# Ternary feed-forward: ScalarE instead of VectorE scales and rounds the x rows

## The edit

VectorE no longer scales and rounds the x rows. ScalarE does it in place, with one activation (scale by the row's step, add the constant). In ScalarE's list the new stage stands behind the rounding of the h rows of the step's own item and ahead of the copy of that item's turned h, and it works on the item three ahead. Who raises the semaphore that TensorE waits for changes with it.

```diff
@@ VectorE @@
-            start_counts(dve, rounded[0])
...
-            def round_row(i, item, x):
-                dve.wait_ge(steps_made[i][item.seq], item.this)
-                dve.tensor_scalar(x, x, steps[i][item.seq][:], ROUND, ALU.mult, ALU.add)\
-                    .then_inc(rounded[i][item.seq], 1)
-
...
                 largest(0, item, xn[seq][:])
-                round_row(0, item, xn[seq][:])
@@ ScalarE @@
-            start_counts(act, rounded[1])
+            start_counts(act, rounded)
...
+            def round_x(item):
+                seq = item.seq
+                act.wait_ge(steps_made[0][seq], item.this)
+                act.activation(xn[seq][:], xn[seq][:], ACT.Identity, scale=steps[0][seq][:], bias=plus_round[:])\
+                    .then_inc(rounded[0][seq], 1)
...
-            pipeline((1, silu_of_gate), (2, copy_xqT), (0, round_h), (0, copy_hqT), (0, lead_wqkv))
+            pipeline((1, silu_of_gate), (2, copy_xqT), (0, round_h), (3, round_x), (0, copy_hqT), (0, lead_wqkv))
```

## The program it belongs to

```python
def _weight_quant(w):
    scale = 1.0 / jnp.clip(jnp.mean(jnp.abs(w)), 1e-05)
    return jnp.clip(jnp.round(w * scale), -1.0, 1.0) / scale      # in effect

def _act_quant(x):
    scale = 127.0 / jnp.clip(jnp.max(jnp.abs(x), axis=-1, keepdims=True), 1e-05)
    return jnp.clip(jnp.round(x * scale), -128.0, 127.0) / scale  # in effect

def _bitlinear(x, w):
    return jnp.einsum('bsi,oi->bso', _act_quant(x), _weight_quant(w))

xn = _layernorm(x)                                  # 256 columns
gate = jax.nn.silu(_bitlinear(xn, w_gate))          # 1024 columns
up = _bitlinear(xn, w_up)                           # 1024 columns
x = x + _bitlinear(gate * up, w_down)               # 256 columns
```

## The kernel as it stood

| | before |
|---|---|
| median of the runs | 3179.65 us |
| the profiled execution's own time | 3182.73 us |
| span of the profiled execution | 3180.8 us |
| busy, share of the span | PE 94%, DVE 70%, ACT 54%, POOL 41% |
| the stage of the change | 150 to 260 us of the span |

### Its profile

The page is one execution under the profiler, slowest core; times in us unless marked ns, Lnnn a source line. Parts: engine busy times, 40 slices in busy tenths (PEclk is TensorE's granted clock), DMA queues, the critical chain, the costliest instruction groups (busy, mean ns, idle before and its releaser), DMA issues.

```text
span 3180.8 us, 76739 instructions
## 1 busy us (share of the span) xinstructions
PE 2997.2 (94%) x31026; PEld 2619.2 (82%) x31034; DVE 2216.4 (70%) x3496; ACT 1726.3 (54%) x2719; POOL 1311.4 (41%) x1665
## 2 busy tenths in 40 slices
PE   7867969999999999999999999999999999999999
PEld 6646858888988888988888988879888889888889
DVE  6685757776577776677775677775777766777765
ACT  4565545555555555555555555555555555555554
POOL 1022344444344544254443345453345443444440
PEclk9998989999999999999999999999999999999999
DMA  3100010001110002110002200012100011100011
GB/s 135 40 2 6 16 52 21 21 18 54 54 48 20 19 21 64 42 50 20 19 20 75 61 21 21 19 40 62 54 20 18 22 53 54 49 20 18 22 35 51
DMA packets 84409, 115.78 MB, mean 36 GB/s; under 512 B 12876, under 2 KB 70746, under 8 KB 80730
## 3 DMA queue, kind: packets, MB, share of 16 engines
q1 hardware_dynamic: 71130, 67.98, 7.1%
q10 hardware_dynamic: 12928, 42.91, 5.2%
HBM read 55.93 MB, written 4.19 MB: 19 GB/s over the span
## 4 chain that ended last, share of the span: by engine, by line
PE 54%; DVE 16%; issue 6%; ACT 5%; POOL 3%; SPq 1%; DMA 1%; DVEq 0%; ACTq 0%; POOLq 0%
PE pair L1896 11%; DVE top L1452 7%; PE pair L2001 4%; DVE probs L1455 3%; DVE sums L1441 3%; PE pair L2003 3%; PE pair L2002 3%; PE pair L1953 3%; ACT probs L1710 3%; PE pair L1880 3%; PE pair L1882 3%; PE pair L1881 3%; PE pair L1937 3%; PE small L1902 3%; PE small L1904 3%
## 5 line engine op out<-in xcount | busy, mean ns | idle before, releaser
L1308 POOL TENSOR_TENSOR rot<-rot,sin_part 128x1024 f32<-128x1024 f32 x186 | 443.4, 2384 | 505.8 <-DVE rot L1426 505.8
L1710 ACT ACTIVATE probs<-probs 128x1024 f32<-128x1024 f32 x192 | 203.3, 1059 | 320.2 <-DVE probs L1455 320.2
L1315 POOL TENSOR_TENSOR rot<-rot,inverse 128x1024 f32<-128x1024 f32 x192 | 365.9, 1906 | 21.3 <-POOL rot L1308 0.4
L2001 PE MATMUL pair<-x_hi,w_hi 128*114 128x256 f32 (+1 forms) x1152 | 330.7, 287 | 6.7 <-DVE x_lo L1575 6.7
L2003 PE MATMUL pair<-x_hi,w_lo 128*114 128x256 f32 (+1 forms) x1152 | 325.3, 282 | 0.0
L2002 PE MATMUL pair<-x_lo,w_hi 128*114 128x256 f32 (+1 forms) x1152 | 324.3, 281 | 0.0
L1880 PE MATMUL pair<-wqkv_hi,x_hi 128*128 128x512 f32 x720 | 300.1, 417 | 2.4 <-DVE x_lo L1482 2.4
L1882 PE MATMUL pair<-wqkv_hi,x_lo 128*128 128x512 f32 x720 | 283.6, 394 | 0.0
L1881 PE MATMUL pair<-wqkv_lo,x_hi 128*128 128x512 f32 x720 | 281.6, 391 | 0.0
L1661 ACT ACTIVATE work<-pair 128x1024 f32<-128x1024 f32 x186 | 189.3, 1018 | 165.7 <-PE pair L1882 165.4
L1452 DVE TENSOR_REDUCE top<-pair 128x8 f32<-128x1024 f32 x192 | 234.2, 1220 | 54.7 <-PE pair L1938 54.7
(11 more groups left out here) (264 smaller groups left out, 9097.3 us busy)
## 6 DMA issues: line engine op xcount, KB each, us to landing
V<-V ACTq DMA_DIRECT2D x96, 260.0 KB, 2.9
probs<-in_attn_w SPq DMA_DIRECT2D x30, 512.0 KB, 3.6
fw<-in_ffn_w ACTq DMA_DIRECT2D x6, 2140.0 KB, 9.2
xs<-stream SPq DMA_DIRECT2D x192, 64.0 KB
xs<-stream SPq DMA_DIRECT2D x192, 63.5 KB
attn_rest<-in_attn_w SPq DMA_DIRECT2D x6, 1152.0 KB, 5.5
layer_tables<-in_rope SPq DMA_DIRECT2D x6, 1024.0 KB, 5.7
bit_raw<-in_bit_w SPq DMA_DIRECT2D x3, 1024.0 KB, 7.1
```

Source lines behind the costliest of these rows:

```text
L1308: pool.tensor_tensor(rot[i][:], rot[i][:], sin_part[i][:], ALU.add).then_inc(rotated[i][seq], 1)
L1315: pool.tensor_tensor(rot[i][:], rot[i][:], inv.to_broadcast([P, HEADS, HD]), ALU.mult)\
L2001: mm(out, w1_hi[:, c, at:at + n], x_hi[:, c, :, :], start=(c == 0), stop=False)
```

## Timing with the edit

New time over old: 1.0036, so close to no change.

The changed kernel takes 3191.28 us (median; 3189.28 to 3192.81) against 3179.83 us for the kernel before on the same chip: a ratio of 1.0036, 95% interval 1.0026 to 1.0047, or 11.45 us more. The profiled execution after took 3191.28 us, its span is 3189.4 us.

What follows compares the result with a forecast made beforehand. The prediction took a TensorE and ScalarE loop to bound the ternary feed-forward at 5.60 us per item. A new 6.2 us loop costs 6.5 us over twelve items, plus a few tenths at the start: 3186.6 us, range 3183.0 to 3191.5.

Steps and rivals of the forecast that it cites:

- a loop over TensorE and ScalarE: Ternary feed-forward: turning h, gate, up, down, turning and copying next x, rounding next h set the 5.60 us period, not VectorE.
- The time of 3175.4 us: Rival: VectorE's work sets the feed-forward period, so 0.35 us times 12 comes off; no separate chance given.
- the loop at 6.2 us: Feed-forward: add to steps 3.47, hand-over, x rounding, copy of h 1.12, down matmuls: 6.2 us per item against 5.60.
- the loss at 6.5 us: Twelve feed-forward items: seven times 0.6 and five times 0.45 us make 6.5; the start adds a few tenths.
- put at 0.45: ScalarE's rounding of x inside the new loop: about 0.45 us, estimated from the 0.47 us copy of 256 elements.
- seven and five: Of twelve items, five carry a ScalarE weight copy, already have a longer period and lose 0.45 us; seven lose 0.6.
- the clock: TensorE idles somewhat more per item; a granted clock below 1.00 would enlarge the loss, stretching the upper end; no size given.

## Review

### Why the prediction was right, and which term was too small

**What set the period before.** The prediction said that VectorE, though busy 54.16 of 60 us, does not set the 5.60 us per item, but a loop over TensorE and ScalarE does. The first half is shown: with the x rounding taken off VectorE and run on ScalarE behind the copy of the turned h, the plain items still take 5.60 us, and VectorE only idles more (0.63 or 0.64 us before each add in place of 0.23). The time of 3175.4 us, which would have followed had VectorE's work set the pace, did not come. The second half is read from the trace of the kernel before and has no run of its own: TensorE works without a wait from the turning of h to the next turned x, ScalarE copies that and rounds the next h, and TensorE waits for it.

```profile
205.59 1.09 PE L923 MATMUL bit_turned<-ident,bit_h 128*128 128x128 f32 x8 [1.69 <-ACT bit_h L862]
...
209.12 0.38 PE L904 MATMUL bit_low_bank<-ident,bit_xn 128*128 128x128 f32 x2
...
209.54 0.47 ACT L856 ACTIVATE bit_xqT<-bit_low_bank,bit_minus_round 128x256 bf16<-128x256 f32 x1 [0.70 <-PE bit_low_bank L904]
...
209.91 1.23 ACT L862 ACTIVATE bit_h<-bit_h,bit_plus_round,bit_steps 128x1024 f32<-128x1024 f32 x1
```

**The main cause.** ScalarE's list is run in order, and the new pass stands ahead of the copy of the turned h but waits for the steps of an x three items ahead, which VectorE makes only after the add, statistics, multiplication and maximum of that item. So add, steps, x pass, copy of h, down matmuls and the next add form one loop. In the trace after, ScalarE idles 1.69 us before the pass, starts it 0.04 us after the steps' end, starts the copy 0.51 us later, and the period is 6.24 us against 5.60. The parts were taken singly. A pass of the same size in the same place that waits for nothing left the plain period at 5.60 us and the time at 3180.02 us. The wait without the pass made it 5.76. Wait and pass together make 6.25 (6.23 to 6.25 in eleven of twelve periods when TensorE's clock stays at 1.00); the same pass behind the copy makes 5.60 in the plain items. It is the pass behind a late wait and ahead of the copy, not the pass by itself, that costs.

**The sum of the loop.** The prediction put the loop at 6.2 us and the loss at 6.5 us. With six matmuls without use put into TensorE's wait for the rounded h, its clock stayed at 1.00, and the twelve periods of the changed kernel took 75.15 us against 67.79 before: 7.36 us, 0.9 more than predicted. The parts of the loop were 3.46 from add to steps, 0.04, 0.51 for the pass, 1.09 and 0.06 for the copy and its hand-over, 1.08 for down: 6.24. The pass had been put at 0.45, estimated from the 0.47 us of the copy of the turned x. The Trainium skill, on the page "ScalarE: Activation LUTs", section "Rules for kernel authors", budgets about 0.3 us for an activation with a bias per partition and about 0.83 ns per element, which would be an estimate of 0.51 us for 256 elements. The trace has 0.60 us for the pass itself, which has a scale per partition too, and 0.51 us from its start to the start of the next. Of the twelve periods before, eight took 5.60 us and four 5.74, not seven and five: a weight copy lengthens the period after it, so the fifth falls outside the twelve.

**The term that was too small: the clock.** The prediction said that more idle time might lower TensorE's clock, gave it no price, and left it to the upper end of the range. It happened in four periods of twelve: 7.29, 7.28, 7.70 and 7.55 us in place of 6.25. In the profiles this is worth 4.83 us (79.98 us for the twelve periods after, less 75.15 with the idle time filled). The account closes: 7.36 for the loop, 4.83 for the clock, 0.20 at the start, less 1.49 in the last three items, where the kernel before had its own slow stretch (granted clock 0.55 from 253 to 255 us), is 10.90 us, the stage's difference. The start and the last items vary on their own: over all eight profiles of this case the time from the table load to the first add is 24.49 to 26.17 us, and from the thirteenth add to the next table load 15.92 to 18.13. By medians the clock's share is smaller, 2.3 us (11.45 us more than before, and 9.12 with the idle time filled); the profile with filled idle time is that of its shortest execution. So the loop's 7.4 us is the larger part, and the clock's 2 to 5 us the rest. That is why the time, 3191.28 us, came out near the upper end of 3183.0 to 3191.5, and not at 3186.6. The loop was foreseen; that the clock's part still fitted into the range, by 0.2 us, is luck, since nothing had been added up for it.

**What stays open.** With the pass behind the copy the kernel was still 6.5 us slower than before, 3.7 with the idle time filled as well. The profiles show 6.23 us in place of 5.74 in the four periods with a weight copy, 1.9 us in all, where ScalarE's list from the copy of h to the rounding of the next h has no idle time. In a longer execution they show the lower clock in two of those periods and in the last three items. What lengthens the other executions, with the idle time filled or not, was not profiled.

### What to carry to other kernels

Before work is moved to an engine with idle time, read in the timeline what that idle time lies in front of, and when the moved work's input arrives: a pass of 0.6 us fitted for nothing into a gap of 1.18 us when its data was there, and cost 0.65 us per plain item when its data came after the gap had ended. In an in-order list, place work that waits for something late behind whatever others wait for, and then check the steps that have no gap there. When a new wait lengthens TensorE's idle time, price the clock as a term of its own, from stretches of the same trace at either level.

### What the runs showed of the hardware

In the kernel before, TensorE idled 1.69 us before the turning of h in each period of 5.60 us, and the clock stayed at 1.00 from 180 to 240 us. After, it idled 1.69 and 0.47 us in each period of 6.25 us, and the clock fell to the lower level in some periods and not in others: the turning of h took 1.87 us at 207.03 and 1.09 us at 214.31, behind the same 1.69 us of idle time. The other slow periods followed 1.69, 2.18 and 2.17 us of it. With ScalarE's new pass put behind the copy of the turned h, TensorE idled 2.32 us before the turning of h four times in a row; three times the turning took 1.09 us and the fourth time 1.97. So in these rows the length of the last idle time does not settle whether the clock falls. With the larger wait of the changed kernel filled by six matmuls, 1.46 us of work, it stayed at 1.00 in the one execution that was profiled. The Trainium skill's page "TensorE: Matmul & The Clock Gate", Part 1, "What's actually happening", describes a gate with two levels, 1.2 and 2.4 GHz, whose default is the lower and which activity releases. The rows agree on the two levels (the same four gate matmuls took 1.91 and 1.03 us), and the filled wait fits with activity. That the clock would fall after idle times as short as 1.69 and 0.47 us, as it first did, was not expected.

The same kernel, with the pass behind the copy, took 3179.78 us in one execution and 3184.43 in another, with mean granted clocks of 0.990 and 0.984: executions of one kernel differ in where and for how long they meet the lower clock.
